# Iterated attention: the Newton step of the rstd moves from GpSimd to VectorE, with the small work around it put in other places

**Profile.** One profiled execution on the slowest core, in us unless ns is written; L12 is line 12 of the kernel. 1 busy time (PEld: TensorE's weight loads), 2 busy tenths in 40 slices (PEclk: granted clock), 3 DMA queues, 4 the chain that ended last, 5 costly groups with the idle time before them and its releaser, 6 DMA issues.

```text
span 3262.3 us, 75374 instructions
## 1 busy us (share of the span) xinstructions
PE 3053.8 (94%) x25142; PEld 2378.4 (73%) x25143; DVE 2604.0 (80%) x5906; ACT 2428.4 (74%) x6888; POOL 2040.5 (63%) x2229
## 2 busy tenths in 40 slices
PE   6999999998699998999988999999999999999997
PEld 5777777766578877788776777777777777777775
DVE  7999999976977776466458888888888888888886
ACT  6888888884355547536437888888888888888885
POOL 3423322222355555525418999999999999999994
PEclk8999999999799998999999999999999999999998
DMA  3221322200000001200100000000000000000000
GB/s 116 65 66 61 125 85 81 80 27 7 1 1 1 1 3 48 62 24 11 53 14 1 2 2 2 2 2 2 2 2 2 2 2 1 2 2 2 2 2 27
DMA packets 67148, 80.50 MB, mean 25 GB/s; under 512 B 7696, under 2 KB 57936, under 8 KB 66512
## 3 DMA queue, kind: packets, MB, share of 16 engines
q1 hardware_dynamic: 65472, 75.27, 7.4%
q10 hardware_dynamic: 1296, 0.41, 0.1%
HBM read 56.79 MB, written 18.87 MB: 23 GB/s over the span
## 4 chain that ended last, share of the span: by engine, by line
PE 35%; POOL 14%; DVE 5%; ACT 4%; issue 4%; ACTq 0%; DVEq 0%; POOLq 0%
PE psum L2507 7%; POOL attn_p L2982 6%; PE psum L2489 6%; PE psum L2471 5%; ACT attn_p L2613 2%; PE psum L2534 2%; PE psum L1853 2%; PE psum L1704 2%; POOL attn_qf L2977 2%; PE psum L1946 2%; PE psum L1706 2%; PE psum L1705 2%; PE psum L1753 1%; DVE attn_pt L2771 1%; POOL attn_kl L2972 1%
## 5 line engine op out<-in xcount | busy, mean ns | idle before, releaser
L2982 POOL TENSOR_TENSOR attn_p<-attn_p,sb_few 128x512 f32<-128x512 f32 x768 | 793.5, 1047 | 111.1 <-DVE sb_few L2765 109.6
L2613 ACT ACTIVATE attn_p<-psum,sb_few 128x256 f32<-128x256 f32 x1536 | 720.0, 479 | 65.0 <-DVE sb_few L2758 65.0
L2758 DVE TENSOR_REDUCE sb_few<-psum 128x2 f32<-128x512 f32 x768 | 509.3, 677 | 14.0 <-PE psum L2471 9.9
L2489 PE MATMUL psum<-sb_kept,attn_p 128*128 128x128 f32 x3072 | 414.6, 278 | 35.7 <-DVE attn_pt L2771 30.3
L537 ACT ACTIVATE sb_a_p<-psum,sb_a_nm 128x256 f32<-128x256 f32 x1024 | 406.8, 499 | 10.4 <-DVE sb_a_nm L464 10.2
L2489 PEld LDWEIGHTS psum<-sb_kept,attn_p 128*128 128x128 f32 x3072 | 333.1, 141 | 95.0 <-issue 37.4
L2507 PE MATMUL psum<-attn_pt,attn_v 128*64 128x256 f32 x3072 | 374.6, 386 | 0.0
L464 DVE TENSOR_REDUCE sb_a_nm<-psum 128x2 f32<-128x512 f32 x512 | 328.2, 682 | 39.7 <-PE psum L358 25.7
L2613 ACT ACTIVATION_READ_ACCUMULATOR attn_p<-psum,sb_few 128x1 f32 x1536 | 319.5, 208 | 0.0
L588 POOL TENSOR_TENSOR sb_a_rot<-sb_a_t 128x256 f32<-128x256 f32 x64 | 46.8, 731 | 431.1 <-DVE sb_a_t L444 431.0
L2771 DVE COPY attn_pt<-psum 128x512 f32<-128x512 f32 x384 | 263.4, 686 | 33.4 <-PE psum L2489 28.5
(11 more groups left out here) (440 smaller groups left out, 7968.3 us busy)
## 6 DMA issues: line engine op xcount, KB each, us to landing
sb_a_spread<-a_spilled SPq DMA_DIRECT2D x96, 256.0 KB, 3.0
a_spilled<-sb_a_part_hi SPq DMA_DIRECT2D x64, 128.0 KB
a_spilled<-sb_a_part_lo SPq DMA_DIRECT2D x64, 128.0 KB
sb_a_spread<-a_spilled SPq DMA_DIRECT2D x32, 128.0 KB, 2.7
sb_gate_up<-in_L_ffn_Wg SPq DMA_DIRECT2D x32, 128.0 KB
sb_gate_up<-in_L_ffn_Wu SPq DMA_DIRECT2D x32, 128.0 KB
sb_down_w<-in_L_ffn_Wd SPq DMA_DIRECT2D x32, 128.0 KB, 2.6
sb_x<-in_L_attn_x SPq DMA_DIRECT2D x4, 512.0 KB, 7.5
```

Source lines behind the costliest of these rows:

```text
L2489: mm = pe.transpose(PT(e)[:, kt * N + t * P:kt * N + (t + 1) * P], Pr[p % 3][:, e, t, kt * P:(kt + 1) * P], c.ident)
L2613: ins = act.activation(Pr[p % 3][:, e, t, :], S(p, e)[:, t * N:(t + 1) * N], ACT.Exp, bias=nm[:, p % 4, e, t:t + 1], accum_out=rsum[:, p % ...
L2758: dve.tensor_reduce(nm[:, p % 4, e, :], S(p, e).rearrange("p (t n) -> p t n", t=TB), AX.X, ALU.max, negate=True).then_inc(maxed.sem, 1)
L2982: pool.tensor_tensor(P3, P3, spread(rinv[:, p % 4, e, :], N), ALU.mult).then_inc(normed[e].sem, 1)
```

**Starting point.**

| what | value |
|---|---|
| median of 3 runs | 3264.41 us (3263.62 to 3264.7) |
| the profiled execution, its time and its span | 3263.62 us, 3262.3 us |
| busy share of the span | PE 94%, DVE 80%, ACT 74%, POOL 63% |
| mean granted TensorE clock | 0.979 |
| busy in 1900 to 2400 us | PE 479.57, DVE 426.44, ACT 434.13, POOL 462.53 us |
| chain that ended last, by engine | PE 35%, POOL 14%, DVE 5%, ACT 4% |

**Computes.**

```python
def step(carry, _):
    q_cur, converged = carry
    scores = einsum('bhqd,bhkd->bhqk', q_cur, k) / scale
    attn = softmax(scores, axis=-1)
    out = einsum('bhqk,bhkd->bhqd', attn, v)
    diff = norm(out - q_cur)
    q_new = where(converged, q_cur, out)
    return ((q_new, converged | (diff < UPDATE_STEPS_EPS)), None)
q, k = layernorm(heads(x @ Wq + bq), gamma, beta), layernorm(heads(x @ Wk + bk), gamma, beta)
v = heads(x @ Wv + bv)
(q_final, _), _ = lax.scan(step, (q, False), None, length=3)
merged @ Wo + bo          # merged: q_final with its heads put side by side
```

**Patch.** The Newton step of groups 1 to 31 leaves GpSimd (four operations on 128x16) and is done by VectorE with three operations, the function that the first group used already. It stands in turns 3 and 4 behind the third maxima. Around it: the variance of k goes from turn 3 to turn 2, two sums of squares and two step_end move to other places of VectorE's turn, the first low part of a turn comes ahead of an inverse, the bias of group u + 2 no longer stands between two low parts, one difference on GpSimd goes from turn 3 to the head of turn 4, and ScalarE's second first_high goes from turn 5 to the head of the next group. Two waits in the variance and the sums go, since newton now runs on the same engine as they do.

```diff
--- before.py
+++ after.py
@@ -2674,7 +2674,6 @@
                     elif i == 5:
                         lay(u + 1, 3)
                         first_high(u + 1, 0)
-                        first_high(u + 1, 1)
 
             def behind_keep(u, i):
                 if i == 1 and u:
@@ -2686,6 +2685,8 @@
                 u, i = divmod(r, UR)
                 a, b = 2 * (r - 1), 2 * (r - 2)
                 turning, rising = 0 <= b < NPS, 0 <= a < NPS
+                if i == 0 and 0 < u < NU:
+                    first_high(u, 1)
                 if rising:
                     exps(a, 0)
                 behind_first_exps(u, i)
@@ -2724,19 +2725,15 @@
 
             def sum_squares(u, n):
                 dve.wait_ge(*squared(4 * u + n))
-                if n == 2:
-                    dve.wait_ge(*varied(2 * u))
                 dve.tensor_reduce(ss[:, n % 2, :], sq[:, n % 2, :].rearrange("p (h d) -> p h d", d=HD3), AX.X,
                                   ALU.add).then_inc(summed.sem, 1)
 
             def variance(u, n):
                 dve.wait_ge(*summed(4 * u + 2 * n + 1))
-                if u:
-                    dve.wait_ge(*refined(2 * u + n - 1))
                 dve.tensor_scalar(v_[:, :, :], ss[:, :, :], 1.0 / HD3, 1e-5, ALU.mult, ALU.add).then_inc(varied.sem, 1)
 
-            def newton_first(n):
-                dve.wait_ge(*rooted(n))
+            def newton(u, n):
+                dve.wait_ge(*rooted(2 * u + n))
                 own(dve.scalar_tensor_tensor(t_[:, :, :], v_[:, :, :], -0.5, rs[:, :, :], ALU.mult, ALU.mult))
                 own(dve.tensor_tensor(t_[:, :, :], t_[:, :, :], rs[:, :, :], ALU.mult))
                 dve.scalar_tensor_tensor(rs[:, :, :], t_[:, :, :], 1.5, rs[:, :, :], ALU.add, ALU.mult).then_inc(refined.sem, 1)
@@ -2807,7 +2804,7 @@
             variance(0, 0)
             for n in (2, 3):
                 add_bias(0, n)
-            newton_first(0)
+            newton(0, 0)
             scale_first(0)
             scale_first(1)
             for n in (2, 3):
@@ -2815,7 +2812,7 @@
             variance(0, 1)
             for n in (4, 5):
                 add_bias(0, n)
-            newton_first(1)
+            newton(0, 1)
             scale_first(2)
             scale_first(3)
             add_bias(1, 0)
@@ -2842,8 +2839,6 @@
             def behind_first_maxima(u, i):
                 if i == 0 and 0 < u < NU:
                     split_q(u, 0)
-                elif i == 3 and u + 1 < NU:
-                    variance(u + 1, 0)
 
             def behind_second_maxima(u, i):
                 if i == 0 and u:
@@ -2852,23 +2847,23 @@
                     variance(u + 1, 1)
 
             def behind_third_maxima(u, i):
-                if i == 3 and u + 1 < NU:
-                    sum_squares(u + 1, 2)
-                elif i == 4 and u < NU:
-                    step_end(u, 0)
+                if u + 1 < NU and i in (3, 4):
+                    newton(u + 1, i - 3)
 
             def behind_second_odd(u, i):
                 if u + 1 < NU and i == 0:
                     add_bias(u + 1, 1)
+                if i == 3 and u:
+                    step_end(u - 1, 2)
+                elif i == 4 and u < NU:
+                    step_end(u, 0)
 
             def behind_last_maxima(u, i):
                 if u + 1 < NU:
-                    if i == 1:
-                        add_bias(u + 1, 2)
-                        sum_squares(u + 1, 0)
-                    elif i == 2:
-                        sum_squares(u + 1, 1)
-                        add_bias(u + 1, 3)
+                    if i in (1, 2):
+                        add_bias(u + 1, i + 1)
+                    if i in (1, 2, 3):
+                        sum_squares(u + 1, i - 1)
 
             def behind_inverses(u, i):
                 if u + 1 < NU:
@@ -2876,6 +2871,8 @@
                         add_bias(u + 1, 3 + i // 2)
                     elif i == 3:
                         sum_squares(u + 1, 3)
+                if u + 2 < NU and i == 5:
+                    add_bias(u + 2, 0)
 
             for r in range(TURNS + 4):
                 u, i = divmod(r, UR)
@@ -2903,16 +2900,14 @@
                     invert(a, 1)
                 if i == 0 and 0 < u < NU:
                     split_q(u, 1)
-                elif i == 3 and u:
-                    step_end(u - 1, 2)
+                if turning:
+                    low(b)
                 if rising:
                     invert(a + 1, 0)
                 if turning:
-                    low(b)
-                if u + 2 < NU and i == 5:
-                    add_bias(u + 2, 0)
-                if turning:
                     low(b + 1)
+                if i == 2 and u + 1 < NU:
+                    variance(u + 1, 0)
                 if rising:
                     invert(a + 1, 1)
                 behind_inverses(u, i)
@@ -2949,14 +2944,6 @@
                 s_ = wks[n // 2][:, n % 2, :]
                 pool.tensor_tensor(sq[:, n % 2, :], s_, s_, ALU.mult).then_inc(squared.sem, 1)
 
-            def newton(u, n):
-                own = c.pool_own
-                pool.wait_ge(*rooted(2 * u + n))
-                own(pool.tensor_tensor(t_[:, :, :], rs[:, :, :], rs[:, :, :], ALU.mult))
-                own(pool.tensor_tensor(t_[:, :, :], v_[:, :, :], t_[:, :, :], ALU.mult))
-                own(pool.tensor_scalar(t_[:, :, :], t_[:, :, :], -0.5, 1.5, ALU.mult, ALU.add))
-                pool.tensor_tensor(rs[:, :, :], rs[:, :, :], t_[:, :, :], ALU.mult).then_inc(refined.sem, 1)
-
             def scale(u, n):
                 pool.wait_ge(*refined(2 * u + n // 2))
                 w3 = wks[n // 2][:, n % 2, :].rearrange("p (h d) -> p h d", d=HD3)
@@ -2994,6 +2981,8 @@
                 pool.tensor_tensor(lo, f, hi.bitcast(F32), ALU.subtract).then_inc(x_split.sem, 1)
 
             def before_norms(u, i):
+                if i == 4 and u < NU:
+                    differ(u, 0, 0)
                 if u + 1 < NU:
                     if i == 2:
                         square(u + 1, 2)
@@ -3006,14 +2995,11 @@
                 elif i == 2 and u:
                     differ(u - 1, 1, 1)
                 elif i == 4 and u < NU:
-                    if u + 1 < NU:
-                        newton(u + 1, 1)
                     differ(u, 0, 1)
                 if u + 1 < NU:
                     if i < 2:
                         square(u + 1, i)
                     elif i == 3:
-                        newton(u + 1, 0)
                         scale(u + 1, 0)
                         scale(u + 1, 1)
                     elif i == 4:
@@ -3040,8 +3026,6 @@
                     norm(a + 1, 1)
                 if i == 2 and u + 1 < NU:
                     square(u + 1, 3)
-                elif i == 3 and u < NU:
-                    differ(u, 0, 0)
                 elif i == 5:
                     differ(u, 1, 0)
                 if rising:
```

**Outcome.** Run time went up by 0.69%.

The kernel after takes 3283.9 us (median of 4, 3282.6 to 3290.04) against 3264.01 us of the kernel before in the same measurement: ratio 1.0069, 95% interval 1.0057 to 1.0082. It is slower by 20 us, where 10 us less were forecast. The profiled execution spans 3287.4 us.

A forecast was written before the change was run, and what follows sets the result against it. TensorE, 96% busy in the last stage, could regain roughly 61 us at most. About 15 us from GpSimd's relief, less 5 us for VectorE, left about 10 us, hence 3254 us, range 3230 to 3280.

The forecast's parts named there:

- The bound: Last stage: TensorE is busy 96%, its idle time spread thinly; a faster stage gives back roughly 61 us at most.
- the 27.6 us that it idles on the bank copy: TensorE ahead of the transposes, until VectorE has emptied a bank: 27.6 us that stay, as the change leaves them alone.
- The 10.4 us of waiting for scaled tiles: Last stage: TensorE idles 10.4 us until GpSimd has scaled a tile; counted within the relief of some 0.5 us a group.
- waits of the scores for GpSimd: TensorE idles 19.8 us ahead of the scores; part counted as on GpSimd's account, within some 0.5 us a group.
- The length of the Newton step on VectorE: Three operations per Newton, held while GpSimd runs, may cost VectorE 1.5 to 2.5 us, 3 to 5 us a group.
- The step that failed: VectorE's longer Newton work against its 0.8 us idle ahead of the low parts: 5 us taken off the gain.
- GpSimd's chain loses 2.3 us a group: Turns 3 to 5: 2.3 us leave GpSimd's gapless chain; TensorE takes some 0.5 us a group, about 15 us over 31 groups.
- The way to the other side: Blocked Newton operations delay maxima and low parts by 0.6 us more a group than GpSimd gains: 3280 us; slower 0.24.

**Why the prediction was wrong.**

**The bound was read rightly in part.** TensorE was the fullest engine of the stage, and the 27.6 us that it idles on the bank copy stayed, as the forecast said (26.3). The 10.4 us of waiting for scaled tiles did vanish. But they vanished as well in the kernel that has only the small moves and the Newton step still on GpSimd, so that step leaving GpSimd isn't what it takes. The forecast also counted on waits of the scores for GpSimd; the trace of the kernel before names VectorE's low parts there (13.8 of 19.8 us) and not GpSimd.

**The length of the Newton step on VectorE was right.** The forecast said 1.5 to 2.5 us for three operations, inferred from a variance of 16 elements that took 1.12 us and ended as GpSimd's operation ended. Measured: 1.80 us on average, and in the group traced 1.4 us in turn 3 and 2.3 in turn 4. The Trainium skill (SBUF — State Buffer, Who interferes with whom) says that a VectorE instruction with two SBUF inputs contends with a GpSimd instruction that reads SBUF, and that a tensor_reduce never does on trn2. The traces agree: the two-input operations took 155 to 1201 ns, the sums in the same place 151 to 173 ns.

**The step that failed is what that length costs.** The forecast set it against VectorE's 0.8 us of idle time ahead of the low parts, took 5 us for it in all where 30.1 us of new waiting were measured, and looked for harm at the maxima and the low parts. It never asked what stands right behind the Newton step in VectorE's program. That is the copy of the second pair's odd transposes, on which TensorE's weighing waits, and in turn 4 it has a slack of about 1.3 us: there the copy starts 2.25 us behind the start of the Newton step, of which 1.0 us is the third operation held by a GpSimd difference, and TensorE waits 0.98 us. Once a group, that is 30.1 us in the stage. The later idle time of VectorE can't pay that back, since TensorE has lost the time by then.

This wait of 30.1 us is the main cause of the slower kernel, and three changes that each leave the rest alone show it. With the Newton step of q one place later, behind the copy, the kernel took 3255.42 us. With GpSimd's difference moved behind the scaling, so that the third operation is not held, and VectorE's program as it was, it took 3253.88 us. With three sums of one SBUF input each in the same place, which GpSimd does not hold up (the Newton correction is then left out), it took 3245.16 us. The kernel with the full change took 3283.9 us, and the new wait was absent, or down to 0.3 us, in all three. The sum closes too: 30.1 us on top of 3254 to 3255 us are 3284 to 3285, about what the full change took. That the last of the three is another 9 us below the second goes beyond the wait ahead of the weighing. Its three operations take 0.5 us where the Newton step of the second takes 1.3, and where that pays is open.

**In turn 3 the step does not cost.** There GpSimd's next work is the scaling, which needs the Newton step, so only the first operation is held, the step takes 1.4 us, and no wait ahead of the weighing is counted. When the Newton step alone was moved, a sum of squares (turn 3) and a step_end (turn 4) still stood between it and the copies; the wait came twice a group (67.3 us), and the kernel took 3332.94 against 3265.01 us. This fits a harm that depends on all that stands ahead of the copy, but that kernel differs in the other moves as well, so it is an argument and not a test of these two pieces.

**What was gained came from another part.** The forecast expected 15 us because GpSimd's chain loses 2.3 us a group. With all of the small moves but the Newton step still on GpSimd the kernel took 3257.30 us, 8 us below the 3265.01 of before; with the Newton step on VectorE in a harmless place it took 3255.42. The 2 us between these lie within the uncertainty. So the moves that the forecast gave no gain for bring the 8 us, and the Newton step on VectorE adds next to nothing to them. That is a net figure: it sets the relief of GpSimd against three operations on VectorE, at least one of which is held. With three sums in their place, which nothing holds, the kernel took 3245.16 us, 12 us below the 3257.30 with the Newton step on GpSimd. The relief that the forecast put at 15 us may thus be real, and the holding on VectorE may eat it up even where no wait ahead of the weighing is left; no run has one without the other, so how the 12 us divide is open. Which of the moves gains the 8 us was not tried.

**The way to the other side was named by size and missed by path.** The forecast gave 3280 us for blocked operations that delay maxima and low parts (its own 0.6 us a group over 31 groups is 18.6 us, so 3283). The maxima did not get later: on the pages ScalarE idled 65.0 us for them before and 61.0 after. TensorE did wait longer for the low parts (23.9 us for 13.8), but with the Newton step in harmless places that wait was 25.7 and 27.0 us at 3255 and 3254 us, so it isn't what made the kernel slower.

**What to carry to other kernels.**

Price a piece of side work at the instruction that stands right behind it in the same engine's program, and by who waits for that one, not by the engine's average idle time; ahead of an operand that TensorE needs next, what goes beyond the slack (here 2.25 us against about 1.3) is paid at each pass. A tiny VectorE operation on two SBUF tensors can last as long as the GpSimd operation that it meets, here up to 1.2 us for 0.17, and in a chain of dependent ones each can meet a new one, so put such a chain where the other engine waits for it, or where nothing urgent stands behind it.

**What the runs showed of the hardware that was not expected.**

A VectorE operation on 128x16 elements with two SBUF inputs took 155 to 177 ns when it was not held and up to 1201 ns when it met a GpSimd operation, and two in a row were held one after the other (0.90 and 1.20 us for the second and third of turn 4). The variance, a tensor_scalar on the same tile, was held as well: that of k took 1.03 us in turn 3 and 0.16 when it had been moved to turn 2. That of q stayed in its place in turn 4 and still went from 1.12 to 0.45 us. The counted idle time of TensorE also proved a poor ceiling: with the three sums in the place of the Newton step the waits listed ahead of the transposes and the scores sum to 56.1 us, as they did before the change, and yet the kernel was 20 us faster, with a busy time of 3036.7 us for the same number of matmuls that counted 3053.8 before. Some 8 us of such busy time lie in the score matmuls: from 1700 us on, 4608 of them count 339.4 us in the kernel before, 331.1 with the small moves alone and 332.2 with the full change. Waiting hidden inside the matmuls' recorded time would explain it; that it is waiting was not shown.
